# Routed block: experts chosen by match-and-replace, slots by top-8 search, one-hots in wide 16-bit operations

### Which function is being tuned?

```python
def _L0_ffn_ref(hidden, ...):            # T = 1024, D = 256, E = 32 experts, K = 4 chosen
    logits = flat @ router_w.T
    scores = jnp.sqrt(jax.nn.softplus(logits))
    _, idx = jax.lax.top_k(scores + expert_bias, K)
    topv = jnp.take_along_axis(scores, idx, axis=1)
    topv = topv / (topv.sum(axis=-1, keepdims=True) + 1e-20)
    probs = jnp.zeros((T, E)).at[jnp.arange(T)[:, None], idx].set(topv)
    def body(acc, xs):
        wg, wu, wd, p = xs
        return (acc + p[:, None] * _clamped_swiglu(flat, wg, wu, wd), None)
    out, _ = jax.lax.scan(body, jnp.zeros_like(flat), (gate_w, up_w, down_w, probs.T))
    return out + _clamped_swiglu(flat, shared_gate_w, shared_up_w, shared_down_w)

x = x + 0.5 * _L0_ffn_ref(_layernorm(x), ...)
x = x + _L0_attn_ref(_layernorm(x), ...)
x = x + 0.5 * _L0_ffn_ref(_layernorm(x), ...)
```

### Which lines change?

The four chosen scores are replaced by a constant in a copy (match-and-replace), and `picked` is where copy and original differ; the expert one-hot in the order of choices is gone. The ranks are computed eight tiles wide with the offset added in the same PSUM sum. The four slots of a token are the top of a top-8 search over slot plus one, so its choices are ordered by slot. The place and tile one-hots are laid out with the choice innermost, in fp16, against a wide table of place numbers that GpSimd writes into the not yet used memory of `w_key`, once before each mixture; VectorE makes all of them, `tile_n` too, and GpSimd makes `tile_k`. The weights `prob` are computed in twelve steps spread over the pair loop, their score product by GpSimd ahead of the eleventh gather. The warm-up after the ranks has 40 matmuls instead of 80, those between the first tiles are gone, and two tiles are turned before the first gate and up, in two PSUM banks.

```diff
+PROB_AT = (0, 1, 2, 3, 11, 13, 15, 17, 18, 19, 20, 21)
+SCORES_AT = 10
...
+        place_1h = cut_f16(2, P, COMBOS)
+        tile_k = cut_f16(ST, 2, COMBOS)
...
+        iota_c = w_key[:].bitcast(F16).rearrange("p k h -> p (k h)")[:, 0:P * COMBOS].rearrange("p (c m) -> p c m", m=COMBOS)
...
+            def place_numbers():
+                nc.gpsimd.iota(iota_c, [[1, P], [0, COMBOS]], base=0, channel_multiplier=0,
+                               allow_small_or_imprecise_dtypes=True).then_inc(iota_ready, 1)
+
+            place_numbers()
...
-                pool.wait_ge(picked_ready, FIRST_ROUTE[f] + len(ROUTE_GROUPS[f]))
-                nc.gpsimd.tensor_tensor(chosen_score, onehot, score.unsqueeze(2).to_broadcast([P, NT, K, E]), ALU.mult).then_inc(scores_chosen, 1)
-
-                pool.wait_ge(place_known, f + 1)
-                for t in range(NT - POOL_TILES, NT):
-                    for k in range(K):
-                        ins = nc.gpsimd.tensor_scalar(place_1h[:, t, k, :], iota_p[:], place[:, t, k:k + 1], None, ALU.is_equal)
-                    ins.then_inc(pool_place_ready, 1)
+                pool.wait_ge(tile_1h_ready, f + 1)
+                nc.gpsimd.tensor_tensor(tile_k, tile_1h, choice_c[:].rearrange("p (h t) k -> p h (t k)", h=2).unsqueeze(1).to_broadcast([P, ST, 2, COMBOS]),
+                                        ALU.mult).then_inc(tile_k_ready, 1)
...
+                    if s == SCORES_AT:
+
+                        pool.wait_ge(choices_marked, f + 1)
+                        nc.gpsimd.tensor_tensor(chosen, chosen, score.unsqueeze(2).to_broadcast([P, NT, K, E]), ALU.mult).then_inc(scores_chosen, 1)
...
-                def ranks(lo, hi):
-                    for t in range(lo, hi):
-                        for s in range(t + 1):
-                            mm = pe.matmul(bank[4][:, 2 * P + t * E:2 * P + (t + 1) * E], upper[:] if s == t else ones[:], picked[:, s, :],
-                                           start=(s == 0), stop=(s == t))
-                    return mm
-
-
-                ranks(0, HT)
+
+                at = bank[4][:, 2 * P:2 * P + NT * E]
+                pe.matmul(at, upper[:], picked[:].rearrange("p t e -> p (t e)"), start=True, stop=False)
+                for s in range(NT - 1):
+                    pe.matmul(at[:, (s + 1) * E:NT * E].rearrange("p (t e) -> p t e", e=E), ones[:],
+                              picked[:, s:s + 1, :].to_broadcast([P, NT - 1 - s, E]), start=False, stop=False)
                 pe.wait_ge(cnt_copied, f + 1)
-                pe.matmul(bank[7][:, 0:E], cnt_rep[:], upper_e[:], start=True, stop=True)
+                pe.matmul(at.rearrange("p (t e) -> p t e", e=E), cnt_rep[:], upper_e[:].unsqueeze(1).to_broadcast([E, NT, E]),
+                          start=False, stop=True).then_inc(rank_done, 1)
                 pe.matmul(bank[7][0:E, 64:64 + E], upper_e[:], cnt_rep[:, 0:E], start=True, stop=True).then_inc(off_done, 1)
-                ranks(HT, NT).then_inc(rank_done, 1)
-                warm(80, 5)
+                warm(40, 5)
...
                         if part == 0:
-                            pe.wait_ge(tile_n_ready, f * NT + t + 1)
-                            if t < NT - POOL_TILES:
-                                pe.wait_ge(place_ready, f * (NT - POOL_TILES) + t + 1)
-                            else:
-                                pe.wait_ge(pool_place_ready, f * POOL_TILES + t - (NT - POOL_TILES) + 1)
+                            pe.wait_ge(tile_n_ready, f + 1)
+                            pe.wait_ge(place_ready, 2 * f + t // HT + 1)
                         for k in range(K):
-                            mm = pe.matmul(bank[4][:, part * ST:(part + 1) * ST], place_1h[:, t, k, :],
-                                           tile_n[:, t, k, part * ST:(part + 1) * ST],
+                            mm = pe.matmul(bank[4][:, part * ST:(part + 1) * ST], place_1h[:, t // HT, :, t % HT * K + k],
+                                           (tile_n, tile_k)[part][:, :, t // HT, t % HT * K + k],
...
-                for s in range(4):
-                    turn_x(s, nth(s), f * ST + s)
-                    if s == 3:
-
-                        pe.wait_ge(clipped, base + 1)
-                    if s != 1:
-                        gate_up(max(s - 1, 0), max(s - 1, 0), number(e, max(s - 1, 0)))
-                    warm(4)
+                turn_x(0, nth(0), f * ST)
+                turn_x(1, nth(1), f * ST, 1)
+                gate_up(0, 0, number(e, 0))
+                turn_x(2, nth(2), f * ST + 1)
+                gate_up(1, 1, number(e, 1))
+                turn_x(3, nth(3), f * ST + 2, 1)
+
+                pe.wait_ge(clipped, base + 1)
+                gate_up(2, 2, number(e, 2))
...
-                act.wait_ge(tile_1h_ready, f + 1)
-                for t in range(NT):
-                    nc.scalar.activation(tile_n[:, t, :, 0:ST], tile_1h[:, t], ACT.Copy, scale=token_no[:, t:t + 1]).then_inc(tile_n_ready, 1)
-                for k in range(K):
-                    ins = nc.scalar.activation(tile_n[:, :, k, ST:2 * ST], tile_1h[:, :, k, :], ACT.Copy, scale=float(k))
-                ins.then_inc(tile_k_ready, 1)
...
                 elif n == 2:
+
+                    ins = nc.vector.tensor_copy(taken[:, tiles, 0:K], top8[:, tiles, 0:K])
+                elif n == 3:
                     for t in range(lo, hi):
-                        ins = nc.vector.max_index(idx8[:, t, :], top8[:, t, :], biased[:, t, :])
-                elif n == 3:
-                    ins = nc.vector.tensor_copy(idx_f[:, tiles], idx8[:, tiles, 0:K])
-                elif n == 4:
-                    ins = nc.vector.tensor_tensor(onehot[:, tiles], iota_e[:].unsqueeze(1).unsqueeze(1).to_broadcast([P, count, K, E]),
-                                                  idx_f[:, tiles].unsqueeze(3).to_broadcast([P, count, K, E]), ALU.is_equal)
+                        ins = nc.vector.match_replace(rest[:, t, :], taken[:, t, :], biased[:, t, :], -PAD)
                 if n < CHOOSE_STEPS - 1:
                     own("choose", ins)
                 else:
                     with nc.allow_low_precision(reason="zeros and ones are exact"):
-                        nc.vector.tensor_reduce(picked[:, tiles], onehot[:, tiles].rearrange("p t k e -> p t e k"), AX_X,
-                                                ALU.add).then_inc(picked_ready, 1)
+                        nc.vector.tensor_tensor(picked[:, tiles], rest[:, tiles, 0:E], biased[:, tiles, 0:E],
+                                                ALU.not_equal).then_inc(picked_ready, 1)
...
+                dve.wait_ge(rank_done, f + 1)
+                link(nc.vector.scalar_tensor_tensor(out=slot_e, in0=bank[4][:, 2 * P:2 * P + NT * E].rearrange("p (t e) -> p t e", e=E),
+                                                    scalar=1.0, in1=picked[:], op0=ALU.add, op1=ALU.mult))
+                for t in range(NT):
+                    ins = nc.vector.max(slot8[:, t, :], slot_e[:, t, :])
+                link(ins)
+                link(nc.vector.tensor_scalar(slot_i[:], slot8[:, :, 0:K], -1.0, None, ALU.add))
+                nc.vector.tensor_scalar(split_i[:, 0], slot_i[:], P.bit_length() - 1, None, ALU.logical_shift_right)
+                link(nc.vector.tensor_scalar(split_i[:, 1], slot_i[:], P - 1, None, ALU.bitwise_and))
+                link(nc.vector.tensor_copy(split[:], split_i[:]))
+                dve.wait_ge(iota_ready, f + 1)
+                combos = split[:].rearrange("p w (h t) k -> p w h (t k)", h=2)
+                nc.vector.tensor_tensor(tile_1h, iota_c[:, 0:ST].unsqueeze(2).to_broadcast([P, ST, 2, COMBOS]),
+                                        combos[:, 0].unsqueeze(1).to_broadcast([P, ST, 2, COMBOS]), ALU.is_equal).then_inc(tile_1h_ready, 1)
+                dve.wait_ge(tile_1h_ready, f + 1)
+                nc.vector.tensor_tensor(tile_n, tile_1h, token_c[:].rearrange("p (h t) k -> p h (t k)", h=2).unsqueeze(1).to_broadcast([P, ST, 2, COMBOS]),
+                                        ALU.mult).then_inc(tile_n_ready, 1)
+                for h in range(2):
+                    nc.vector.tensor_tensor(place_1h[:, h], iota_c, combos[:, 1, h].unsqueeze(1).to_broadcast([P, P, COMBOS]),
+                                            ALU.is_equal).then_inc(place_ready, 1)
 
                 dve.wait_ge(off_done, f + 1)
-                nc.vector.tensor_copy(off_bc[:], bank[7][:, 0:E]).then_inc(off_copied, 1)
-                dve.wait_ge(off_copied, f + 1)
-                dve.wait_ge(rank_done, f + 1)
-                link(nc.vector.tensor_tensor(pos_e, bank[4][:, 2 * P:2 * P + NT * E].rearrange("p (t e) -> p t e", e=E),
-                                             off_bc[:].unsqueeze(1).to_broadcast([P, NT, E]), ALU.add))
-                link(nc.vector.tensor_tensor(chosen, onehot, pos_e.unsqueeze(2).to_broadcast([P, NT, K, E]), ALU.mult))
```

(153 more changed lines are left out.)

4 lines of the change are left out of this document (removed).

### Where does the old version spend its time?

One profiled execution on the slowest core, in us unless ns is written; L12 is line 12 of the kernel. 1 busy time (PEld: TensorE's weight loads), 2 busy tenths in 40 slices (PEclk: granted clock), 3 DMA queues, 4 the chain that ended last, 5 costly groups with the idle time before them and its releaser, 6 DMA issues.

```text
span 447.9 us, 8088 instructions
## 1 busy us (share of the span) xinstructions
PE 377.3 (84%) x2260; PEld 298.4 (67%) x2260; DVE 305.8 (68%) x824; ACT 211.0 (47%) x587; POOL 185.4 (41%) x205
## 2 busy tenths in 40 slices
PE   5987899999999319796999999958899999999700
PEld 5676788888888317353568657837688888888600
DVE  5488577778888478986126506598567778878737
ACT  1305477775555015528423433224377776555231
POOL 4026755513666335650002000115655540766624
PEclk9988899999999858989999999987599999999955
DMA  7973387551222470000000100010222220222384
GB/s 248 400 283 144 98 281 226 185 178 37 95 95 96 154 266 15 1 0 0 1 0 0 48 0 1 1 47 1 60 87 80 84 72 0 97 94 84 108 321 149
DMA packets 19436, 46.35 MB, mean 103 GB/s; under 512 B 3648, under 2 KB 7872, under 8 KB 19392
## 3 DMA queue, kind: packets, MB, share of 16 engines
q1 hardware_dynamic: 13248, 29.03, 17.8%
q0 software_dynamic: 6144, 16.79, 11.7%
HBM read 34.27 MB, written 11.53 MB: 102 GB/s over the span
## 4 chain that ended last, share of the span: by engine, by line
PE 68%; DVE 18%; DMA 5%; POOL 3%; ACT 3%; issue 2%; SPq 0%; DVEq 0%; ACTq 0%
PE bank L555 25%; PE bank L569 12%; PE bank L669 6%; PE bank L676 6%; DVE x_tok L1204 4%; PE bank L648 4%; PE bank L535 3%; PE bank L564 3%; DMA arena<-y_rows 3%; POOL arena L381 3%; PE bank L443 2%; DVE arena L1021 2%; DVE bn L976 2%; DVE arena L1228 1%; PE bank L464 1%
## 5 line engine op out<-in xcount | busy, mean ns | idle before, releaser
L555 PE MATMUL bank<-w_gu,arena 128*128 x504 | 131.3, 383 | 1.1 <-ACT arena L830 0.9
L555 PEld LDWEIGHTS bank<-w_gu,arena 128*128 128x128 f32 x504 | 86.4, 191 | 14.3 <-ACT arena L830 1.7
L398 POOL DMA_INDIRECT y_rows<-arena,y_row x64 | 62.5, 976 | 54.4 <-DVE arena L1161 48.0
L390 POOL DMA_INDIRECT arena<-n_rows,x_row x64 | 62.4, 976 | 40.4 <-PE bank L535 34.4
L569 PE MATMUL bank<-w_d,arena 128*128 x252 | 75.4, 381 | 0.0
L1137 DVE TENSOR_SCALAR arena<-bank 128x256 f32<-128x256 f32 x126 | 53.4, 424 | 32.3 <-PE bank L555 31.6
L1161 DVE SCALAR_TENSOR_TENSOR arena<-arena,again,bank 128x256 f32 x126 | 60.5, 481 | 16.8 <-issue 8.1
L808 ACT COPY arena<-bank 128x128 f32<-128x128 f32 x126 | 33.4, 265 | 52.3 <-PE bank L564 52.2
L804 ACT COPY arena<-arena 128x256 f32 x126 | 51.0, 405 | 14.9 <-ACT arena L790 14.7
L443 PE MATMUL bank<-upper,ones 128*128 128x128 bf16 x506 | 38.7, 245 | 21.1 <-DVE var_eps L1222 16.7
L371 POOL TENSOR_TENSOR rstd<-var_eps,neg_half 128x4 f32<-128x4 f32 (+1 forms) x11 | 11.6, 1061 | 105.2 <-DVE var_eps L989 91.9
(11 more groups left out here) (153 smaller groups left out, 473.0 us busy)
## 6 DMA issues: line engine op xcount, KB each, us to landing
w_gu<-in_wgu SPq DMA_DIRECT2D x16, 512.0 KB, 6.6
arena<-y_rows SPq DMA_DIRECT2D x16, 512.0 KB, 6.0
w_d<-in_wd SPq DMA_DIRECT2D x16, 256.0 KB, 7.3
n_rows<-n_tok SPq DMA_DIRECT2D x4, 512.0 KB, 6.0
w_sq<-in_wsq SPq DMA_DIRECT2D x5, 256.0 KB, 2.9
x_tok<-in_x SPq DMA_DIRECT2D x2, 512.0 KB, 4.1
arena<-n_rows,x_row POOLq DMA_INDIRECT x64, 2.8
w_key<-in_wkey SPq DMA_DIRECT2D x2, 512.0 KB, 4.7
```

The lines of the kernel that those rows point to most:

```text
L390: nc.gpsimd.indirect_dma_start(out=xs[:, s % XRING, :], out_offset=None, in_=n_dram, in_offset=bass.IndirectOffsetOnAxis(ap=x_row[:, s:s + ...
L398: nc.gpsimd.indirect_dma_start(out=y_dram, out_offset=bass.IndirectOffsetOnAxis(ap=y_row[:, s:s + 1], axis=0), in_=y_all[:, s, :], in_offs ...
L555: mm = pe.matmul(bank[2 + u % 2][:, 0:2 * I], xsT[:, u % 2, k, :], w_gu[:, bass.ds(e, 1), k, :], start=(k == 0), stop=(k == KD - 1))
```

### What were the times without the change?

| | |
|---|---|
| median of 3 runs | 449.82 us (449.16 to 449.9) |
| profiled execution | 449.66 us, span 447.9 us |
| granted TensorE clock, mean | 0.919 |
| busy: TensorE / VectorE / ScalarE / GpSimd | 84% / 68% / 47% / 41% |
| chain that ended last, by engine | TensorE 68%, VectorE 18%, DMA 5%, GpSimd 3%, ScalarE 3% |

### What was expected?

The prediction took a serial chain of TensorE, VectorE and GpSimd ahead of each pair loop as the bound, not bandwidth. Savings of 2.7 + 1.3 + 2 x 2 + 2 x 2.5 = 13 us, less 3, gave 439.8 us, range 435 to 446.

### Did it help?

New time over old: 1.0134, so slower.

The changed kernel takes 455.59 us (median of 4 runs, 454.38 to 455.97) against 449.49 us (4 runs) for the kernel before: ratio 1.0134, 95% interval 1.0104 to 1.0164. It is slower by 6 us where 10 us less had been forecast. The profiled execution has a span of 453.7 us, 5.8 more than before.

What follows compares the result with a forecast made beforehand.

Steps and rivals of the forecast that it cites:

- VectorE's 0.3 us free per pair: Pair loop: weight steps run on VectorE, which has only some 0.3 us free per pair; part of a 3 us deduction.
- 3 us off: Deduction from the 13 us saving for strided one-hot reads, the later first gate matmul and weight steps in the pair loop.
- the strided reads: TensorE reading the one-hots with a stride; a cost counted within the 3 us deduction, not sized alone.
- the new order of turns: First gate matmul now behind the second turned tile; a cost counted within the 3 us deduction, not sized alone.
- The choice of experts: Ahead of the gather: expert one-hot and reduction go, one compare stays; saves 2.7 us in the first mixture, 1.3 in the second.
- The slots: Ahead of the gather: one 256-wide operation, eight top-8 searches, shorter conversions and fewer rank matmuls save 2 us per mixture.
- The place one-hots: Ahead of the gather: GpSimd's eight pieces, 6.19 us, become VectorE operations; 2.5 us saved in each mixture.
- the likelier of two cases: Place one-hots: packed 16-bit operands at twice the rate take 3.7 us, saving 2.5; otherwise 7.3 us, nothing saved.
- The path to a slower kernel that was named: Half the warm-up matmuls: low clock some 10 us further into each loop, VectorE at plain rate; about 452 us; slower 0.05.

### Why was the prediction wrong, and what was right in it?

The forecast was 439.8 us (435 to 446), faster with a chance of 0.91; the kernel took 455.59 us.

**The main cause.** The change makes the weights `prob` in the pair loop: VectorE marks which expert each choice of a token is, the marks are multiplied by the scores, and the sums become the weights. It puts one of these operations, the product of marks and scores, into GpSimd's stream ahead of the eleventh of the 32 row gathers. GpSimd works in order. In the first mixture it stood there 5.05 us for marks that VectorE makes only behind the fourth pair, then multiplied for 2.35 us, and the gathers behind came too late for the ring of four tile buffers that they fill: TensorE stood 4.04 us for gathered rows, 0.87 us for an operation of VectorE that the product held up, and did the next pairs at a granted clock of 0.55. Each pair loop grew from 94 to 101.4 us. With that product four gathers later, and nothing else changed, the kernel took 443.47 us, the first loop 96.3 and the second 93.9 us; with the product on VectorE it took 441.42 us and the loops 94.0 and 93.9 us. With the wait kept and the product left out it took 445.93 us, and in its profiled execution, one of 448.9 us, the loops were 4.2 and 3.1 us longer than before the change. So neither half alone makes the loss: the wait alone costs 3 to 4 us per loop in that profile, and by the medians some 4.5 us for both loops together; the product at its later place costs 2 us in the first loop and nothing in the second; both in the one place cost 7 per loop. That the two costs do not simply add is shown. Why is my reading of the profiles: the gathers are late by the sum of wait and product, the held VectorE operation stops TensorE 0.9 and 1.2 us more, which it did not with either half alone, and the low clock follows. In the second loop TensorE fell to 0.50 after the stall with both, and stayed at 1.00 with the wait alone:

```profile
334.00:338.00 4.00, 1.83 (x10) 1.54 (x11) 0.55 (x3) 0.99 (x3) 3.09 (x4) 1.00 0.36 103
338.00:342.00 4.00, 4.00 (x25) 3.54 (x24) 3.21 (x9) 3.00 (x10) 2.49 (x4) 1.00 0.35 100
...
342.00:346.00 4.00, 4.00 (x12) 3.18 (x12) 1.50 (x4) 1.26 (x5) 1.69 (x2) 0.50 0.27 75
```

The first two windows are of the run with the wait alone, the last of the changed kernel.

**The step that failed.** The prediction took the weights in the loop as a matter of VectorE's 0.3 us free per pair, and took 3 us off for this, the strided reads and the new order of turns together. It priced the engine whose steps were listed and never followed GpSimd's stream, where the diff shows a wait for VectorE in front of a gather. In place of those 3 us the loops alone lost 14.5 us. The price on VectorE was in fact nil: with all sixteen steps of the weights on VectorE the loop kept its 94 us.

**The choice of experts: right in the first mixture, half of the forecast in the second.** Forecast 2.7 and 1.3 us. Measured at the end of `picked`, the mask of chosen experts: 29.15 to 26.47 us in the first mixture, 2.7; in the second, counted from the end of the first loop, 0.7. There the sum was mis-sized: the last group's one-hot and reduction took 0.43 and 0.58 us before, and the compare in their place takes 0.22, so that no more than 0.8 us could go.

**The slots: right in sum.** Forecast 2 us each, from a shorter search for each choice's slot. From `picked` to the split slot numbers it was 6.3 and 6.9 us before and is 4.7 and 4.0 us now: 1.6 and 2.9 saved.

**The place one-hots: mis-sized.** Forecast 2.5 us saved in each mixture by doing them in wide operations, as the likelier of two cases, if packed 16-bit operands run at twice the rate. They do: 2,048 elements in 1.21 us, where 1,024 of 32 bits took 1.22. But from the split numbers to the last one-hot only 0.7 us was saved in each mixture (6.30 to 5.63 us and 6.29 to 5.64 us). GpSimd's multiply of 2.62 us beside them kept the first one-hot at 3.14 us; in a run with the multiply moved behind them, both took 1.22 us and the last ended 3.7 us after the split numbers, the length that had been forecast. The Trainium skill, "SBUF — State Buffer", section "SBUF: two separate sides", says that VectorE and GpSimd share one pair of ports as an exclusive lock, held for a whole instruction, when VectorE reads two SBUF inputs or runs in a two-port mode. The trace agrees in three places: this one-hot; the pair loop's gate operation, which multiplies two SBUF operands and took 2.40 us instead of 0.35 beside the product of 2.35; and, once the multiply was moved, an operation of 0.24 us that took 2.00.

**The path to a slower kernel that was named.** It was that with half of the warm-up matmuls the low clock reaches further into each loop, with 452 us. The side was right and the mechanism was not. In the second mixture the windows from 315 to 319 us have 0.50 with either count of warm-up matmuls, and with the weights on VectorE the loops are as long as before with the same few warm-up matmuls. Inside the loops the low clock came behind the stall. Only ahead of the first loop did it last longer than before, in the windows from 36 to 48 us (before, from 42 to 46); two executions of the same code there differ by 2 us, as shown below.

**What stood ahead of the loops.** Forecast 13 us won, less 3 for everything that stands against it. Measured 3.1 and 5.4, 8.5 us. From the last one-hot to the first pair the first mixture lost 1.9 us, and the second won 1.1. The 1.9 us are mostly the clock in this one execution. In the profile of the run with the product four gathers later, whose code is the same up to there, the last one-hot ends at 36.71 us instead of 36.78, but TensorE's clock is back at its upper level earlier and the first pair starts at 48.2 us instead of 50.3:

```profile
46.00:48.00 2.00, 2.00 (x8) 1.53 (x7) 0.42 (x1) 0.64 (x3) 1.10 (x2) 0.50 0.30 88
...
46.00:49.00 3.00, 2.95 (x16) 2.32 (x15) 1.51 (x5) 2.24 (x9) 2.09 (x4) 1.00 0.30 93
```

The first window is of the changed kernel, the second of the run with the later product, which won 5.2 and 5.8 us ahead of the loops, 11.0 in all. With the product on VectorE it was 7.6 us, so one profile tells this sum only within a few us, and the forecast of 10 us net lies inside what was seen. Something in the code did cost there as well, the strided one-hots: 32 matmuls on them take 2.25 us against 1.03 before, both at a granted clock of 0.50.

```profile
39.64 2.25 PE L517 MATMUL bank<-arena 128*128 128x32 f16 x32
...
43.68 1.03 PE L511 MATMUL bank<-arena 128*128 128x32 f16 x32
```

Restoring the old layout alone was not tried, and neither was the old order of turns.

### What carries over to other kernels?

When an operation moves into a loop, follow every engine's own instruction stream, above all one that also issues DMAs: an operation in front of a gather costs its wait for its inputs as well as its time, and both count against the depth of the ring behind it. Place such an operation where its inputs have long been there, or on an engine that issues no transfers. And two engines that share ports keep a collision when one operation is moved: ask what it will meet at the new place.

### What did the runs show of the hardware?

- A GpSimd multiply with SBUF operands held VectorE up whole, not in part: 2,048 fp16 elements took 3.14 us beside it and 1.21 us alone; the gate operation 2.40 us beside it and 0.34 alone. A one-input `TENSOR_SCALAR` of 64 elements went from 0.24 to 2.00 us.
- A wide fp16 compare or multiply with a broadcast operand ran at twice the rate when all operands were fp16: 0.69 us for 1,024 elements, against 1.22 us before with fp32 inputs and fp16 output. The Trainium skill, "VectorE: DVE Perf Modes", section "Mode 2×_1P — pack two bf16 into one 32-bit read", gives this doubling for two-tensor operations on 16-bit data, and the trace agrees.
- Reading both operands of a small fp16 matmul with a stride (32 bytes in the weights, 64 in the moving operand) raised the median weight load from 104 to 168 ns (before, then after):

```profile
L511 PEld LDWEIGHTS bank<-arena x128: 95/104/113, 37.5 to 316.9; 128*128 128x128 f16 x128
...
L517 PEld LDWEIGHTS bank<-arena x128: 140/168/188, 35.8 to 318.8; 128*128 128x128 f16 x128
L517 PE MATMUL bank<-arena x128: 228/238/260, 35.8 to 318.8; 128*128 128x32 f16 x128
```

  Which of the two strides costs was not separated.
